# Expert down projection of layer 1: hidden units as the moving side, weights per tile in two column halves

**Profile.** One profiled execution on the slowest core, in us unless ns is written; L12 is line 12 of the kernel. 1 busy time (PEld: TensorE's weight loads), 2 busy tenths in 40 slices (PEclk: granted clock), 3 DMA queues, 4 the chain that ended last, 5 costly groups with the idle time before them and its releaser, 6 DMA issues. The chain is left out here.

```text
span 1036.3 us, 18790 instructions
## 1 busy us (share of the span) xinstructions
PE 787.0 (76%) x6193; PEld 539.6 (52%) x6201; DVE 591.0 (57%) x1294; ACT 402.6 (39%) x719; POOL 345.4 (33%) x297
## 2 busy tenths in 40 slices
PE   6927469966999999946999985724204999999991
PEld 5616335643333333323777754613202999999991
DVE  2263646645666665563999983474631555555552
ACT  1221124433545454434777753421121333333330
POOL 4020220001232322232667572047771333333331
PEclk9965569976989999976999996955556999999996
DMA  9210013310000000003544440030161011110106
GB/s 273 72 35 22 0 22 45 47 13 0 1 1 1 1 1 1 0 1 44 78 59 66 61 61 0 0 121 27 39 198 27 22 27 28 27 26 24 27 15 127
DMA packets 134722, 42.45 MB, mean 41 GB/s; under 512 B 119022, under 2 KB 130414, under 8 KB 134638
## 3 DMA queue, kind: packets, MB, share of 16 engines
q1 hardware_dynamic: 123950, 34.29, 17.5%
q0 software_dynamic: 4608, 4.79, 1.4%
q10 hardware_dynamic: 6096, 2.47, 1.0%
HBM read 22.05 MB, written 7.96 MB: 29 GB/s over the span
## 5 line engine op out<-in xcount | busy, mean ns | idle before, releaser
L1302 POOL DMA_INDIRECT outs<-x_yg,x_yid x80 | 76.5, 957 | 158.7 <-DVE x_yg L1403 146.5
L1362 PE MATMUL PS<-w,x_hid 128*128 x960 | 126.0, 270 | 0.6 <-DVE x_xs L1392 0.6
L1316 ACT ACTIVATE x_sil<-PS 128x512 f32<-128x512 f32 x120 | 71.7, 597 | 131.7 <-PE PS L1348 131.5
L1362 PEld LDWEIGHTS PS<-w,x_hid 128*128 128x128 f32 x960 | 119.4, 191 | 4.4 <-issue 0.8
L1347 PE MATMUL PS<-x_xs,whi 128*128 128x256 f16 x440 | 103.1, 274 | 1.0 <-DVE x_xs L1392 1.0
L1774 POOL TENSOR_TENSOR d_hwo<-d_tq,d_wb 128x512 f32<-128x512 f32 (+1 forms) x40 | 51.9, 1297 | 152.8 <-ACT d_wb L1727 99.0
L1348 PE MATMUL PS<-x_xs,wlo 128*128 128x256 f16 x440 | 102.7, 273 | 0.0
L1653 DVE TENSOR_TENSOR d_tq<-d_sil,PS 128x512 f32<-128x512 f32 (+2 forms) x88 | 60.4, 686 | 71.0 <-ACT d_sil L1719 64.6
L1411 DVE TENSOR_TENSOR x_hid<-x_sil,PS 128x512 f32<-128x512 f32 x80 | 55.1, 688 | 67.2 <-ACT x_sil L1316 67.1
L1719 ACT ACTIVATE d_sil<-PS 128x512 f32<-128x512 f32 (+2 forms) x88 | 52.6, 598 | 86.8 <-PE PS L1489 86.7
L1101 POOL DMA_INDIRECT rows<-ROW,r_pos x64 | 67.9, 1061 | 26.4 <-issue 18.6
(11 more groups left out here) (309 smaller groups left out, 1622.6 us busy)
## 6 DMA issues: line engine op xcount, KB each, us to landing
KB<-in_w SPq DMA_DIRECT2D x8, 704.0 KB, 5.3
KB<-e_kq SPq DMA_DIRECT2D x72, 64.0 KB, 2.8
VBE<-e_vs SPq DMA_DIRECT2D x36, 128.0 KB, 3.7
IM<-in_x SPq DMA_DIRECT2D x8, 512.0 KB, 11.0
x_xt<-rows SPq DMA_DIRECT2D x41, 66.0 KB, 2.0
KB<-c_kq SPq DMA_DIRECT2D x64, 32.0 KB, 2.1
KB<-outs SPq DMA_DIRECT2D x8, 256.0 KB, 4.9
w<-in_w SPq DMA_DIRECT2D x1, 1536.0 KB, 8.1
```

Of the source, the lines that this page charges most:

```text
L1302: nc.gpsimd.indirect_dma_start(out=out_dram, out_offset=bass.IndirectOffsetOnAxis(ap=yid[:, a, b:b + 1], axis=0), in_=yg[:, a, b, :], in_o ...
L1316: nc.scalar.activation(sil[:, q % PAIRS], PS[:, 2 * (q % PAIRS), :], ACT.Silu, scale=1.0 / WSCALE).then_inc(sil_ok, 1)
L1362: last = nc.tensor.matmul(PS[:, outputs(n), b * C:(b + 1) * C], hid_t[0:rows, q % PAIRS, v * ETOK + b * P:v * ETOK + (b + 1) * P], w2[0:ro ...
```

**Timings so far.**

| What | Value |
|---|---|
| median of 3 runs | 1038.2 us |
| the profiled execution, its own time | 1038.08 us |
| its span | 1036.3 us |
| TensorE matmul busy, share of span | 787.0 us, 76% |
| VectorE / ScalarE / GpSimd busy | 591.0 / 402.6 / 345.4 us |
| expert stage, first 128x256 projection to last down group | about 797.4 to 1008.6 us |
| TensorE busy in 850 to 900 us, granted clock | 50.00 us of 50.00, 1.00 |
| TensorE busy in 740 to 780 us (routing) | 0.19 us of 40.00 |

**Computes.**

```python
topk_probs, topk_idx = jax.lax.top_k(probs, TOP_K)
...
h1 = jnp.einsum('nc,ehc->neh', flat, w1)
h3 = jnp.einsum('nc,ehc->neh', flat, w3)
h = jax.nn.silu(h1) * h3
y = jnp.einsum('neh,ech->nec', h, w2)
out = jnp.einsum('ne,nec->nc', gates, y)
```

**Patch.** w2 is no longer resident. For each tile its expert's w2 (128 x 6 x 64 floats, 192 KB) is loaded to one of four fixed buffers. It is the stationary side of `down`, 64 columns wide: the first chunk of a unit writes sums to partitions 0 to 63, the second to 64 to 127, and 256 hidden rows move. ScalarE copies the sums of a tile to SBUF (`sums`); `fold` multiplies them by a fold matrix on TensorE, which adds the two halves and puts rows back on partitions. The result goes to the bank that also holds the turned rows. `turn` and `split` move from the first unit to the second, and `gated` comes one unit later.

```diff
-            whi, wlo, w2 = WX1
+            whi, wlo = WX1
...
-                    sp.dma_start(w2[:].rearrange("p (e n) -> p e n", e=NE), d["w2_1"].rearrange("e p j c -> p e (j c)")).then_inc(w2_in, 16)
...
-                AHEAD = 2 if U == 1 else 1
+                AHEAD = 1
...
                 def turned(a):
-                    return PS[0:C, TURN_BANK if U == 1 else OUT_BANK + (a + 1) % 2, a % 2 * ETOK:(a % 2 + 1) * ETOK]
+                    return PS[0:C, TURN_BANK, 0:ETOK]
+                down_sums = PS[:, OUT_BANK, 0:ETOK]
...
                 def outputs(a):
-                    return OUT_BANK if U == 1 else OUT_BANK + a % 2
+                    return PS[:, TURN_BANK, 0:P]
...
+                    def load_weights(n):
+                        ex = sp.value_load(EXI[0:1, n:n + 1], min_val=0, max_val=NE - 1)
+                        sp.dma_start(w2t[:, n % UW], d["w2_1"][bass.ds(ex, 1)].rearrange("e p j c -> p (e j) c")).then_inc(w2_in[n % UW], 16)
+
                     for n in range(UN):
                         load(n)
+                        if n < UW:
+                            load_weights(n)
                     for n in range(UN, NET + AHEAD):
                         sp.wait_ge(yg_ok, n - UN + 1 + PRIME)
                         load(n)
+                        load_weights(n - UW)
+                    for n in range(NET + AHEAD - UW, NET):
+                        sp.wait_ge(dn_mm, n - UW + 1)
+                        load_weights(n)
...
+                    def sums(n):
+                        act.wait_ge(dn_mm, n + 1)
+                        if n >= 2:
+                            act.wait_ge(y_mm, n - 1)
+                        nc.scalar.activation(oT[:, n % 2], down_sums, ACT.Copy).then_inc(oT_ok, 1)
...
                         nc.scalar.activation(sil[:, q % PAIRS], PS[:, 2 * (q % PAIRS), :], ACT.Silu, scale=1.0 / WSCALE).then_inc(sil_ok, 1)
-                        if q % U == 0:
+                        if q % U == 1:
                             split(q // U + AHEAD)
+                        if q >= LAG and (q - LAG) % U == U - 1:
+                            sums((q - LAG) // U)
...
-                        if n > 0:
+                        if n >= 3:
+                            pe.wait_ge(yg_ok, n - 2 + PRIME)
+                        elif n > 0:
                             pe.wait_ge(xs_ok, n)
-                        if U > 1 and n > 0:
-                            pe.wait_ge(yg_ok, n)
...
-                    def down(q, ex):
+                    def down(q):
                         n, u = q // U, q % U
                         pe.wait_ge(hid_ok, q + 1)
+                        if u == 0:
+                            pe.wait_ge(w2_in[n % UW], 16 * (n // UW + 1))
+                        if u == 0 and n >= 1:
+                            pe.wait_ge(oT_ok, n)
                         for v, j in enumerate(units[u]):
                             rows = P if j < full else rest
-                            for b in range(2):
-                                last = nc.tensor.matmul(
-                                    PS[:, outputs(n), b * C:(b + 1) * C], hid_t[0:rows, q % PAIRS, v * ETOK + b * P:v * ETOK + (b + 1) * P],
-                                    w2[0:rows, bass.ds(ex * ((full + 1) * C) + j * C, C)], start=(j == 0 and b == 0), stop=(j == full and b == 1))
+                            last = nc.tensor.matmul(down_sums[v * C:(v + 1) * C], w2t[0:rows, n % UW, j, :],
+                                                    hid_t[0:rows, q % PAIRS, v * ETOK:(v + 1) * ETOK], start=(u == 0), stop=(u == U - 1))
                         if u == U - 1:
-                            last.then_inc(y_mm, 1)
+                            last.then_inc(dn_mm, 1)
+
+                    def fold(n):
+                        pe.wait_ge(oT_ok, n + 1)
+                        if n + 2 < NET + AHEAD:
+                            pe.wait_ge(xs_ok, n + 3)
+                        else:
+                            pe.wait_ge(yg_ok, n + PRIME)
+                        for b in range(2):
+                            last = nc.tensor.matmul(outputs(n)[:, b * C:(b + 1) * C], oT[:, n % 2, b * P:(b + 1) * P], k("fold")[:, 0:C],
+                                                    start=True, stop=True)
+                        last.then_inc(y_mm, 1)
...
-                    for q in range(nq + LAG):
+                    for q in range(nq + LAG + 1):
                         if q < nq:
                             n = q // U
                             up(q, of[n])
-                            if q % U == 0:
+                            if q % U == 1:
                                 turn(n + AHEAD)
...
-                        if q >= LAG:
-                            down(q - LAG, of[(q - LAG) // U])
+                        if q > LAG and (q - LAG - 1) % U == U - 1:
+                            fold((q - LAG - 1) // U)
+                        if LAG <= q < nq + LAG:
+                            down(q - LAG)
...
                         last.then_inc(hid_ok, 1)
-                        if u == 0:
+                        if u == 1:
                             split(n + AHEAD)
-                        if q >= LAG and (q - LAG) % U == U - 1:
-                            gated((q - LAG) // U)
+                        if q > LAG and (q - LAG - 1) % U == U - 1:
+                            gated((q - LAG - 1) // U)
```

More of the change, by code:

```diff
@@ L1187, in weights1 @@
             stage = KB[:, 1].rearrange("p s l -> p (s l)")[:, 0:2 * wcols].rearrange("p (b w) -> p b w", b=2)
-            whi_ok, wlo_ok, w2_in = sem(ctx, "w1_whi_ok"), sem(ctx, "w1_wlo_ok"), sem(ctx, "w1_w2_in")
+            whi_ok, wlo_ok = sem(ctx, "w1_whi_ok"), sem(ctx, "w1_wlo_ok")
             w_in = [sem(ctx, f"w1_w_in{i}") for i in range(2)]
-            whi, wlo, w2 = WX1
+            whi, wlo = WX1
             class W:
@@ L1203, in finish @@
                         sp.dma_start(stage[:, e % 2], d["w13_1"][e]).then_inc(w_in[e % 2], 16)
-                    sp.wait_ge(w2_in, 16)
                 @staticmethod
@@ L1220, in weights1, with experts @@
             return W
-        def experts(layer, whi, wlo, w2):
+        def experts(layer, whi, wlo):
             hid = HID0 if layer == 0 else HID1
@@ L1247, in experts @@
                 yid = tile(ctx, nm + "_yid", [P, UN, 2], U32)
-                (xT_mm, hi_ok, xs_ok, up_mm, sil_ok, hid_ok, y_mm, yg_ok, y_sum, h_ok, out_done) = (
-                    sem(ctx, f"{nm}_{n}") for n in ("xT_mm", "hi_ok", "xs_ok", "up_mm", "sil_ok", "hid_ok", "y_mm", "yg_ok", "y_sum",
+                oT = tile(ctx, nm + "_oT", [P, 2, ETOK])
+                UW = 4
+                w2t = tile(ctx, nm + "_w2t", [P, UW, full + 1, C])
+                w2_in = [sem(ctx, f"{nm}_w2_in{i}") for i in range(UW)]
+                (xT_mm, hi_ok, xs_ok, up_mm, sil_ok, hid_ok, dn_mm, oT_ok, y_mm, yg_ok, y_sum, h_ok, out_done) = (
+                    sem(ctx, f"{nm}_{n}") for n in ("xT_mm", "hi_ok", "xs_ok", "up_mm", "sil_ok", "hid_ok", "dn_mm", "oT_ok", "y_mm", "yg_ok", "y_sum",
                                                      "h_ok", "out_done"))
@@ L1316, in _ @@
                         nc.scalar.activation(sil[:, q % PAIRS], PS[:, 2 * (q % PAIRS), :], ACT.Silu, scale=1.0 / WSCALE).then_inc(sil_ok, 1)
-                        if q % U == 0:
+                        if q % U == 1:
                             split(q // U + AHEAD)
+                        if q >= LAG and (q - LAG) % U == U - 1:
+                            sums((q - LAG) // U)
+                    sums(NET - 1)
                 @block.tensor
@@ L1402, in gated @@
                         nc.vector.tensor_copy(yid[:, a], xt[:, a, :, C])
-                        nc.vector.tensor_tensor(yg[:, a], PS[:, outputs(n), 0:2 * C].rearrange("p (b c) -> p b c", b=2),
+                        nc.vector.tensor_tensor(yg[:, a], outputs(n).rearrange("p (b c) -> p b c", b=2),
                                                 bc(xt[:, a, :, C + 1], C), ALU.mult).then_inc(yg_ok, 1)
@@ L1416, in _ @@
                         last.then_inc(hid_ok, 1)
-                        if u == 0:
+                        if u == 1:
                             split(n + AHEAD)
-                        if q >= LAG and (q - LAG) % U == U - 1:
-                            gated((q - LAG) // U)
-                    for q in range(NET * U - LAG, NET * U):
+                        if q > LAG and (q - LAG - 1) % U == U - 1:
+                            gated((q - LAG - 1) // U)
+                    for q in range(NET * U - LAG - 1, NET * U):
                         if q % U == U - 1:
@@ L2109, in build @@
         with ExitStack() as w_ctx:
-            WX1 = [tile(w_ctx, "whi1", [P, NE * W1C], F16), tile(w_ctx, "wlo1", [P, NE * W1C], F16),
-                   tile(w_ctx, "w2_1", [P, NE * (HID1 // P + 1) * C])]
```

(1 more changed line is left out.)

**Estimate beforehand.** The fold's wait for the split was taken to bound the expert loop at 5.45 us a tile: +3 us over 40 tiles and +1 us tail gave about 1042 us, set to 1040 for possibly shorter down groups; range 1022 to 1054.

**After the run.** New time over old: 1.0179, so slower.

The changed kernel took 1050.98 us (median of 20 runs), the kernel before 1034.07 us (median of 20 runs): ratio 1.0179, 95% interval 1.0153 to 1.0205. It is slower; the interval lies above 1 and leaves open whether by more or less than 2%. A few executions fall into a slower state; the ratio is taken over the others alone, so it is not quite the quotient of the two medians (1.0164). The profiled execution took 1055.19 us, its span is 1053.0 us.

A forecast was written before the change was run, and what follows sets the result against it.

The forecast's parts named there:

- The work: TensorE's own work per expert tile: projections 2.39, down groups 1.71, fold 0.5, turn 0.22, together 4.82 us; not expected to be reached.
- all three down groups at 0.57 us: Expert stage: each down group at 256 columns estimated at 0.57 us from dense-stage pairs, 1.71 us a tile.
- The loop: Expert stage: fold waits for VectorE's split of the tile two ahead, making a tile 5.45 us against 5.38.
- the forecast +3 us for the stage: Expert stage: tiles of 5.45 us against 5.38 us add 3 us over 40 tiles.
- The forecast stall of 0.6 us: Ahead of the fold: TensorE has 1.44 us of work to fill the wait for the split, so stalls about 0.6 us.
- The weight loads: Per-tile w2 loads, issued about three tiles ahead, should stay hidden; the replaced 1.5 MB load gives nothing back.
- The longer tail: Behind the last tile: sum copy, fold and gating add about 1 us.
- The rival to the fast side: Expert stage: earlier split or mostly covered fold wait, tile towards 4.82 us, up to 22 us less; over 1% faster: 0.27.

**Why the prediction was wrong.**

The forecast was 1040 us, hardly any change from the 1038.2 us known then, with 1022 to 1054 as the range. Measured were 1050.98 us against 1034.07 us, 1.79% slower. The time lies in the range; that hardly anything would change was wrong.

**Main cause.** One expert tile takes 5.70 us where it took 5.38 us, 12.8 us over 40 tiles, and two limits of nearly the same length hold it there. One is TensorE's own work, 5.64 us (the 5.90 us with the earlier split, less the time idle there): the last hidden chunk has 42 rows and does not run beside the 128-row chunk in the other column half, so the third down group takes 1.15 us and not 0.58 us. The other is a wait, 5.70 us around the loop: the fold's result shares a bank with the turned rows of the tile two ahead, so it can't start before VectorE has split them. With the chunk padded to 128 rows alone the tile stayed at 5.71 us, and TensorE stood idle for 0.54 us ahead of the fold. With turn and split one unit earlier alone it took 5.90 us, of which TensorE stood idle for 0.26 us ahead of the turn. With both it took 5.35 us, and with the turn also moved behind the down group 5.10 us: 1024.38 us, ratio 0.9866 (0.9792 to 0.994) to the kernel before. So the loss is not in the form of the matmuls, but in its last chunk and its order.

**The work was mis-sized.** The prediction priced all three down groups at 0.57 us from the dense stage of layer 0, where a pair of matmuls has equal rows, 126 and 126 or 128 and 128. Two groups measured 0.58 us, the third 1.15 us. It was also missing the hand-over: in the new trace the projection at 885.76 has streamed at 885.87 and the down group starts at 885.97; 0.09 to 0.10 us are lost ahead of two groups of each tile, which the old form did not lose. Such a gap could have been read ahead of the change: in the dense stage of the kernel before, projections start 0.22 us apart, and a 16-row matmul starts 0.31 us after one (353.06 and 353.37). TensorE's work was forecast at 4.82 us a tile. As it stands in the trace it is 2.44 for projections + 2.31 for down groups + 0.54 for the fold + 0.22 for the turn + 0.19 for hand-overs = 5.70 us; 0.05 us of this belong to the wait, since a fold that waits for nothing takes 0.49 us. The page "TensorEngine Tiling (Array Packing)" of the Trainium skill, section "Key Properties", says that "Changing tiling mode (not just tile) drains the TensorE". The traces fit it in part: the 42-row chunk's weights are loaded 0.58 us after those of the 128-row chunk, and 0.09 to 0.10 us pass between a full-width projection and a half-width down group. But the turn, 64 columns wide too, starts without a gap behind a projection (881.62 + 0.11 = 881.73), and the gap stands behind it; that a drain is what makes the gap is not shown.

**The loop was right in its shape and 0.25 us short.** The prediction held that the fold waits for the split: 1.97 from the projections ahead of the turn to the end of the split + 0.1 for the release + fold 0.5 + two down groups 1.14 + two projection groups 1.74 = 5.45 us. From the projection that has streamed at 881.73 the trace gives 1.97 to the end of the split (883.70), 0.16 to the start of the fold, 0.54 fold, 1.16 for two down groups, 1.77 for two projection groups and 0.10 for one hand-over: 5.70 us. The step that failed is this sum, four of its terms a little low and the hand-over missing; 0.25 us a tile are 10 us, most of the difference between the forecast +3 us for the stage and the measured 11.8 us. Correcting the 0.57 us of the third group alone would have given nearly the same tile by the other limit. The forecast stall of 0.6 us is not to be seen after the change, because the long third group covers it; it is seen (0.54 us) once that group is short. Padding alone, at 5.71 us a tile, shows that the sum would have failed in the same way with the down groups at their forecast length. That two wrong terms came out at almost the same tile is chance.

The program has this wait because it keeps VectorE's read and TensorE's write of one bank apart in time. The page "PSUM — Partial Sum Buffer" of the Trainium skill, section "PSUM bank collisions raise a hardware error", wants engines kept apart by bank and quadrant and not by address; by this rule fold and turned rows can't go their own ways in one bank at different columns. No run here shows a collision, and moving them to different columns without the wait was not tried.

**What held.** The weight loads never held TensorE: none of its waits names one. The clock stayed at 1.00 in the stage, the higher of its two levels (2.4 GHz). The longer tail was forecast at 1 us and is 1.3 us. The two halves do run together where the rows match: four passes of 256 columns hold the engine for 0.58 us, and in the dense stage a pair over 512 columns takes 1.01 us, a lone half-width matmul 1.00 us.

**The rival to the fast side**, 4.82 us a tile and 1016 us, would have needed both limits gone. With both gone the tile took 5.10 us and the kernel 1024.38 us.

**What stays open.** The medians differ by 16.9 us, stage and tail of the profiled executions by 13.1 us. The rest lies ahead of the stage, where the code is the same but for the dropped load. There the seven profiled executions of the changed kernel and its variants, with the same code but for one filling with zeros, start the stage anywhere from 786.0 to 801.0 us. With the kernel before as the eighth, the start goes with the clock granted in the first 200 us: 786.0 to 794.8 us in the five executions at 0.84, 797.4 to 801.0 us in the three at 0.78 or 0.79, the kernel before and the changed kernel among them. So I can't put the 3.6 us between these two down to the change.

**What to carry to other kernels.**

Price each matmul of a packed group by its own rows: a short last chunk (42 or 64 rows here) ran by itself and not beside the full one. Padded to 96 or 128 rows it ran beside it, so the padding took no TensorE time. When a loop is bound by one engine's work, work out also the longest chain of waits around the loop, term by term from starts in the trace. Here the two were 5.64 and 5.70 us, and taking away either one gave nothing until the other went too. A bank shared by two stages is a wait in both directions (fold for split, turn for gating): place each write so late that the other engine's read of the bank has ended before TensorE gets there, as the turn behind the down group did.

**What the runs showed of the hardware.**

- Two float32 matmuls over 128 rows into the two column halves hold TensorE for 0.58 us at 256 columns. With 42 and 128 rows they run one after the other and take 1.15 us, so the pair costs as much as one. At 512 columns a pair takes 1.01 us and a lone half-width matmul over 84 rows 1.00 us.
- A 96-row matmul ran beside a 128-row one (third group 0.65 us in the trace, tile 5.34 us), a 64-row and a 42-row one did not (1.22 us in the trace, tiles 5.90 and 5.70 us).
- Going from full-width projections to half-width down groups costs 0.09 to 0.10 us each time, and so does going from the turn to a down group (0.09 us). Between projections and old full-width down groups, between projections and the turn, and between projections and the fold, no such gap stands in the traces.
